# Two layers, an attention and two layers more, on 8 cores: later calls in a new order, PSUM banks laid anew, zeros in front of four pieces

## What was changed

```diff
         turn(15, 0, Q)
+        turn_p(14, 0)
+        turn_rows(13)
         turn(15, 0, K)
-        turn_p(14, 0)
+        turn(15, 1, K)
         scores(15, 0)
-        turn_rows(13)
-        turn(15, 1, K)
         down(12)
+        turn_p(14, 1)
         turn(15, 1, Q)
-        turn_p(14, 1)
+        turn_p(14, 2)
+        scores(15, 1)
+        turn_p(14, 3)
         turn_y(12)
-        scores(15, 1)
-        turn_p(14, 2)
-        turn_p(14, 3)
         values(14, 0)
         values(14, 1)
         turn_p(15, 0)
         turn_back(13)
         turn_p(15, 1)
         wo(14)
+        values(15, 0)
         to_gate(13, 0)
-        values(15, 0)
-        turn_p(15, 2)
         to_gate(13, 1)
         to_gate(13, 2)
-        turn_p(15, 3)
+        turn_p(15, 2)
+        turn_rows(14)
         to_up(13, 0)
         to_up(13, 1)
         to_up(13, 2)
-        turn_rows(14)
+        turn_p(15, 3)
         down(13)
         values(15, 1)
         turn_y(13)
+        keep_warm("HB", 14, 4)
         turn_back(14)
         wo(15)
         to_gate(14, 0)
...
         to_up(14, 2)
         turn_rows(15)
         down(14)
+        keep_warm("YT", 14, 5)
         turn_y(14)
+        keep_warm("HB", 15, 4)
         turn_back(15)
+        keep_warm("G0", 15, 5)
         to_gate(15, 0)
         to_gate(15, 1)
         to_gate(15, 2)
```

More of the change, by code:

```diff
@@ L773, in _ @@
         turn_back(0)
+        wo(1)
+        project(3, 0, V)
+        to_gate(0, 0)
         turn(2, 1, Q)
-        wo(1)
-        to_gate(0, 0)
+        turn(2, 1, K)
+        to_up(0, 0)
         to_gate(0, 1)
-        turn(2, 1, K)
-        project(3, 0, V)
         to_gate(0, 2)
         scores(2, 0)
-        to_up(0, 0)
+        scores(2, 1)
         to_up(0, 1)
         to_up(0, 2)
-        scores(2, 1)
-        turn(3, 0, K)
         turn_rows(1)
         down(0)
+        turn(3, 0, Q)
+        turn(3, 0, K)
         turn_p(2, 0)
-        turn(3, 0, Q)
         scores(3, 0)
+        project(4, 0, Q)
+        project(4, 1, Q)
         turn_p(2, 1)
-        project(4, 0, Q)
         project(4, 0, K)
-        project(4, 1, Q)
+        turn_p(2, 2)
+        turn(3, 1, Q)
+        turn_back(1)
+        turn_p(2, 3)
         project(4, 1, K)
-        turn_p(2, 2)
-        turn_p(2, 3)
         values(2, 0)
-        turn_back(1)
+        values(2, 1)
         turn(3, 1, K)
-        values(2, 1)
-        turn(3, 1, Q)
-        project(3, 1, V)
-        wo(2)
         to_gate(1, 0)
         to_gate(1, 1)
+        wo(2)
         to_gate(1, 2)
@@ L811, in _ @@
         to_up(1, 1)
+        to_up(1, 2)
+        project(3, 1, V)
+        down(1)
+        turn(4, 0, K)
+        turn(4, 0, Q)
         turn_p(3, 0)
-        to_up(1, 2)
-        turn(4, 0, K)
+        turn_p(3, 1)
         turn_rows(2)
-        turn(4, 0, Q)
-        turn_p(3, 1)
-        down(1)
         scores(4, 0)
+        turn(4, 1, Q)
         values(3, 0)
         project(4, 0, V)
-        turn(4, 1, Q)
-        turn_back(2)
-        turn(4, 1, K)
-        turn_p(3, 2)
-        project(5, 0, K)
-        turn_p(3, 3)
-        scores(4, 1)
+        turn(4, 1, K)
+        project(5, 0, K)
+        scores(4, 1)
+        turn_p(3, 2)
+        turn_p(3, 3)
+        turn_back(2)
+        project(5, 0, Q)
         values(3, 1)
-        turn_p(4, 0)
-        project(5, 0, Q)
-        project(5, 1, K)
+        to_gate(2, 0)
         project(4, 1, V)
+        project(5, 1, Q)
+        to_gate(2, 1)
         wo(3)
         project(5, 0, V)
-        to_gate(2, 0)
-        to_gate(2, 1)
         to_gate(2, 2)
+        to_up(2, 0)
         turn_rows(3)
-        to_up(2, 0)
+        turn_p(4, 0)
+        project(5, 1, K)
+        turn_p(4, 1)
         to_up(2, 1)
-        project(5, 1, Q)
         to_up(2, 2)
         down(2)
-        turn_p(4, 1)
         turn_p(4, 2)
+        project(5, 1, V)
+        values(4, 0)
         turn_p(4, 3)
-        values(4, 0)
         turn_back(3)
-        project(5, 1, V)
+        project(6, 0, Q)
         project(6, 0, K)
-        project(6, 0, Q)
+        turn(5, 0, Q)
+        project(6, 1, K)
         to_gate(3, 0)
+        turn(5, 0, K)
+        values(4, 1)
+        to_up(3, 0)
         project(6, 1, Q)
-        turn(5, 0, Q)
-        values(4, 1)
-        turn(5, 0, K)
-        project(6, 1, K)
+        to_gate(3, 1)
         turn(5, 1, K)
-        to_gate(3, 1)
         to_gate(3, 2)
+        to_up(3, 1)
         turn(5, 1, Q)
-        to_up(3, 0)
         scores(5, 0)
+        to_up(3, 2)
         scores(5, 1)
-        to_up(3, 1)
         wo(4)
-        to_up(3, 2)
         down(3)
+        turn(6, 0, Q)
         turn(6, 0, K)
-        turn(6, 0, Q)
         project(6, 0, V)
@@ L874, in _ @@
         scores(6, 0)
-        turn(6, 1, K)
-        project(6, 1, V)
-        turn_rows(4)
-        turn_p(5, 1)
-        project(7, 0, K)
-        turn(6, 1, Q)
+        turn_rows(4)
+        project(7, 0, K)
+        turn_p(5, 1)
+        project(6, 1, V)
+        turn(6, 1, Q)
+        turn(6, 1, K)
         project(7, 0, Q)
@@ L901, in _ @@
         to_up(4, 1)
+        turn_p(6, 3)
         to_up(4, 2)
-        turn_p(6, 3)
         down(4)
-        turn(7, 0, Q)
+        turn(7, 0, K)
         values(6, 1)
         turn_y(4)
-        turn(7, 0, K)
+        turn(7, 0, Q)
         project(7, 1, V)
@@ L964, in _ @@
         to_gate(7, 0)
+        to_gate(7, 1)
         project(8, 1, Q)
+        to_up(7, 0)
+        to_up(7, 1)
+        to_gate(7, 2)
         a_turn(2)
-        project(8, 1, K)
-        to_up(7, 0)
-        to_gate(7, 1)
-        to_gate(7, 2)
-        project(8, 0, V)
-        to_up(7, 1)
         turn_ln(9)
         to_up(7, 2)
+        project(8, 0, V)
+        project(8, 1, K)
         a_project(2, Q)
+        down(7)
         project(8, 1, V)
-        down(7)
         a_scores(4)
         a_scores(5)
+        project(9, 0, V)
         project(9, 0, Q)
         a_project(2, V)
+        a_turn_p(4, 0)
+        project(9, 0, K)
+        turn(8, 0, Q)
         turn_y(7)
-        project(9, 0, V)
         turn(8, 0, K)
-        a_turn_p(4, 0)
-        turn(8, 0, Q)
-        project(9, 0, K)
         a_turn_p(4, 1)
         scores(8, 0)
+        turn(8, 1, K)
         turn(8, 1, Q)
-        turn(8, 1, K)
         a_turn_p(5, 0)
+        scores(8, 1)
+        project(9, 1, Q)
         project(9, 1, K)
         a_turn_p(5, 1)
-        scores(8, 1)
         a_values(4)
-        project(9, 1, Q)
-        a_values(5)
+        project(9, 1, V)
         turn_p(8, 0)
         a_turn(3)
-        project(9, 1, V)
+        a_values(5)
         turn_p(8, 1)
+        a_project(3, Q)
+        a_project(3, V)
         turn_p(8, 2)
-        a_project(3, Q)
-        turn_p(8, 3)
-        a_project(3, V)
         values(8, 0)
         a_scores(6)
+        turn_p(8, 3)
+        turn(9, 0, K)
         turn(9, 0, Q)
-        turn(9, 0, K)
         values(8, 1)
@@ L1016, in _ @@
         turn(9, 1, K)
-        turn_ln(10)
         a_scores(7)
+        project(10, 0, Q)
+        turn_rows(8)
         a_turn_p(6, 0)
         scores(9, 1)
-        turn_rows(8)
-        project(10, 0, Q)
+        a_turn_p(7, 1)
+        a_turn_p(7, 0)
+        a_values(6)
         project(10, 0, K)
-        a_turn_p(7, 0)
-        a_turn_p(7, 1)
-        a_values(6)
         a_values(7)
@@ L1048, in _ @@
         to_up(8, 2)
-        project(11, 0, Q)
         down(8)
+        turn(10, 0, K)
+        project(11, 1, Q)
+        turn_back(9)
         turn(10, 0, Q)
-        project(11, 1, Q)
-        turn(10, 0, K)
-        turn_back(9)
         project(11, 0, V)
+        turn(10, 1, Q)
         turn(10, 1, K)
-        project(11, 1, K)
         to_gate(9, 0)
-        turn(10, 1, Q)
         to_gate(9, 1)
         to_gate(9, 2)
+        project(11, 1, K)
+        to_up(9, 0)
         scores(10, 0)
+        to_up(9, 1)
         scores(10, 1)
-        to_up(9, 0)
-        to_up(9, 1)
         to_up(9, 2)
@@ L1068, in _ @@
         down(9)
+        project(12, 0, Q)
         turn(11, 0, K)
         turn(11, 0, Q)
-        project(12, 0, Q)
         turn_p(10, 0)
         scores(11, 0)
+        turn(11, 1, Q)
+        project(11, 1, V)
+        turn_p(10, 1)
         project(12, 1, K)
-        project(11, 1, V)
-        turn(11, 1, Q)
-        turn_p(10, 1)
         project(12, 1, Q)
@@ L1085, in _ @@
         turn_p(11, 0)
+        wo(10)
+        project(12, 0, V)
+        turn_p(11, 1)
         project(13, 0, K)
-        wo(10)
-        turn_p(11, 1)
-        project(12, 0, V)
+        turn_rows(10)
         turn(12, 0, Q)
-        turn_rows(10)
         turn(12, 0, K)
@@ L1098, in _ @@
         project(12, 1, V)
-        project(13, 1, K)
         values(11, 1)
         project(13, 1, Q)
+        turn(12, 1, Q)
         turn(12, 1, K)
-        turn(12, 1, Q)
         turn_back(10)
@@ L1111, in _ @@
         to_up(10, 1)
+        turn_p(12, 0)
         to_up(10, 2)
+        turn(13, 0, Q)
         turn(13, 0, K)
-        turn_p(12, 0)
```

(538 more changed lines are left out.)

358 lines of the change are left out of this document (170 added, 188 removed), and 111 rows, old and new, of the table USERS.

## The computation

```python
def layer(x, wqkv, qs, ks, wo, lg, lb, w1, b1, w2, b2):
    q, k, v = split(shift_token(x) @ wqkv, 3)           # 8 heads of 64
    q, k = rotary_xpos(l2norm(q) * qs, l2norm(k) * ks)
    x = x + local_attention(q, k, v) @ wo               # windows of 64, look back one window
    a, g = split((layernorm(shift_token(x)) * lg + lb) @ w1 + b1, 2)
    return x + (a * gelu(g)) @ w2 + b2

def ffn(x):                                             # DEPTH = 2
    for l in range(2): x = layer(x, ...)
    return x

x = x + 0.5 * ffn(layernorm(x))
x = x + causal_attention(layernorm(x))                  # one head of 128, scores / sqrt(128)
x = x + 0.5 * ffn(layernorm(x))
```

## The kernel as it stood

| what | us |
|---|---|
| median of 3 runs (lowest, highest) | 382.05 (381.5, 417.17) |
| profiled execution, its own time | 381.72 |
| span in the profile, slowest core (all cores) | 379.9 (377.7 to 379.9) |
| TensorE (PE) busy | 354.5 (93%) |
| ScalarE (ACT) busy | 319.9 (84%) |
| VectorE (DVE) busy | 293.4 (77%) |
| GpSimd (POOL) busy | 271.4 (71%) |

### Its profile

The page is one execution under the profiler, slowest core; times in us unless marked ns, Lnnn a source line. Parts: engine busy times, 40 slices in busy tenths (PEclk is TensorE's granted clock), DMA queues, the critical chain, the costliest instruction groups (busy, mean ns, idle before and its releaser), DMA issues.

```text
span 379.9 us, 10698 instructions; the slowest of 8 cores (377.7 to 379.9 us)
## 1 busy us (share of the span) xinstructions
PE 354.5 (93%) x3852; PEld 288.2 (76%) x3856; DVE 293.4 (77%) x728; ACT 319.9 (84%) x990; POOL 271.4 (71%) x324
## 2 busy tenths in 40 slices
PE   7798899989999999999999999999999999989966
PEld 2476588768888878889877788878788788678754
DVE  3899867978588969597999947899968678874553
ACT  4658988999999999798797889979999997999511
POOL 3899999899758895942349775589999958696100
PEclk9999999999999999999999999999999999999986
DMA  7901114101012011110003010020011012030001
GB/s 173 309 37 42 30 29 98 30 3 29 16 28 57 2 32 29 29 30 3 0 2 69 3 29 2 3 64 22 2 30 37 8 30 58 0 85 16 2 3 41
DMA packets 9189, 14.38 MB, mean 38 GB/s; under 512 B 1328, under 2 KB 4016, under 8 KB 9136
## 3 DMA queue, kind: packets, MB, share of 16 engines
q1 hardware_dynamic: 9136, 13.69, 14.7%
HBM read 5.30 MB, written 0.52 MB: 15 GB/s over the span
## 4 chain that ended last, share of the span: by engine, by line
PE 45%; ACT 24%; DVE 20%; issue 7%; DMA 2%; SPq 1%; POOL 0%; ACTq 0%; DVEq 0%
ACT P L2139 12%; PE PS L534 6%; PE PS L519 5%; PE PS L547 5%; DVE SS L1279 4%; PE PS L607 3%; PE PS L485 3%; DVE T L1287 3%; PE PS L509 3%; PE PS L465 3%; PE PS L586 2%; DMA X<-in_L_attn_x_dram 2%; ACT SQ L2096 2%; DVE SIN L1297 2%; PE PS L467 2%
## 5 line engine op out<-in xcount | busy, mean ns | idle before, releaser
L2139 ACT ACTIVATE P<-PS,MX 128x128 f32<-128x128 f32 x256 | 92.7, 414 | 1.7 <-DVE MX L1313 1.6
L2756 POOL TENSOR_TENSOR T<-T,SIN 128x512 f32<-128x512 f32 x64 | 82.2, 1289 | 15.0 <-DVE SIN L1297 8.7
L2788 POOL TENSOR_TENSOR P<-P,RI 128x512 f32<-128x512 f32 x64 | 66.3, 1043 | 21.0 <-DVE RI L1319 20.9
L2778 POOL TENSOR_TENSOR T<-T,RN 128x512 f32<-128x512 f32 x64 | 66.3, 1053 | 1.0
L2139 ACT ACTIVATION_READ_ACCUMULATOR P<-PS,MX 128x1 f32 x256 | 64.2, 254 | 0.0
L1313 DVE TENSOR_REDUCE MX<-PS 128x4 f32<-128x512 f32 x64 | 43.1, 681 | 15.1 <-PE PS L509 14.9
L465 PE MATMUL PS<-WH,YH 128*128 128x512 f32 x96 | 44.5, 464 | 3.6 <-POOL WL L2740 1.2
L1279 DVE TENSOR_REDUCE SS<-SQ 128x8 f32<-128x512 f32 x64 | 42.3, 674 | 6.0 <-ACT SQ L2096 6.0
L1297 DVE TENSOR_TENSOR SIN<-PS,TAB 128x512 f32<-128x512 f32 x64 | 43.2, 680 | 3.7 <-ACT SQ L2096 2.4
L2096 ACT ACTIVATE SQ<-PS 128x512 f32<-128x512 f32 x64 | 40.3, 646 | 5.5 <-PE PS L467 3.0
L1287 DVE TENSOR_TENSOR T<-PS,TAB 128x512 f32<-128x512 f32 x64 | 43.0, 678 | 0.9 <-ACT SQ L2096 0.5
(11 more groups left out here) (132 smaller groups left out, 839.7 us busy)
## 6 DMA issues: line engine op xcount, KB each, us to landing
VP<-VP SPq DMA_DIRECT2D x60, 128.0 KB, 2.3
ROWS<-in_L_ffn_wqkv_dram SPq DMA_DIRECT2D x3, 256.0 KB, 6.6
ROWS<-in_table_dram SPq DMA_DIRECT2D x2, 384.0 KB, 9.7
ROWS<-in_L_ffn_wqkv_dram SPq DMA_DIRECT2D x1, 768.0 KB, 11.4
ROWS<-in_w_dram SPq DMA_DIRECT2D x1, 682.0 KB, 12.0
X<-in_L_attn_x_dram SPq DMA_DIRECT2D x4, 128.0 KB, 7.4
WO<-in_wo_dram SPq DMA_DIRECT2D x1, 512.0 KB, 10.5
out_dram<-X SPq DMA_DIRECT2D x4, 128.0 KB, 1.9
```

The source lines that it names most:

```text
L2139: ins = act.activation(P[:, g, p, :], PS[:, b, 128 * p:128 * p + 128], ACT.Exp, bias=MX[:, g, p:p + 1], accum_out=SM[:, g, p:p + 1])
L2756: pool.tensor_tensor(T1[:, k, :], T1[:, k, :], SIN[:, x, :], ALU.add).then_inc(added[x], 1)
L2778: pool.tensor_tensor(heads, heads, RN[:, t % 2, i, HEADS * x:HEADS * x + HEADS].unsqueeze(2).broadcast_to([128, HEADS, DH]), ALU.mult).the ...
L2788: pool.tensor_tensor(P[:, g], P[:, g], RI[:, g, :].unsqueeze(2).broadcast_to([128, NPAIR, 128]), ALU.mult).then_inc(p_scaled, 1)
```

## On the chip

Slower: a run takes 1.6% more time than it did.

| kernel | us, median | ratio to before, 95% interval |
|---|---|---|
| before | 381.94 | |
| after | 388.0 (387.22 to 388.77) | 1.0165 (1.0143 to 1.0186) |

The change made the kernel 6.1 us slower. Runs in which one die showed a lower clock are left out of all ratios, and of the medians of the experiments where they would move one by over 0.1 us. The page of after, profiled on its slowest core (core 0): the span, the busy rows, the tenths of TensorE and its granted clock, and the start of the chain that ended last.

A forecast was written before the change was run, and what follows sets the result against it. TensorE was taken to bound the kernel. From 382.05 us, minus 2.4 (clock held in the tail), plus 0.2 (cost of the zeros), minus 1.5 (new order) gave 378.3 us, range 374.2 to 382.0 us.

The forecast's parts named there:

- TensorE bounds the kernel: Whole kernel: TensorE is the limiting engine, busy for 354.48 of 380 us.
- The zeros hold the clock in the tail: Last turns: added matmuls of zeros fill TensorE's waits and keep full clock, giving back 2.4 us at 0.2 us cost.
- The new order can only win idle time: Between 90 and 350 us: of 7.2 us TensorE idle time, the reordered calls win 1.5 us net.
- The way to a slower kernel: Saturated stretches and tail: new order and shared banks add 5 us of waits, zeros outlast theirs; slower by over 2%: 0.03.

## Looking back

### Why the prediction missed

The main cause of the 6.1 us is the new order of the calls. Without the zeros, the new order and its banks took 390.1 us against 381.36, so they cost 8.7 us; the zeros alone took 379.2 us, so they gave 2.2 us back. The plan of the banks is not the cause: laid anew under the new order, with half of the bank waits gone (12.1 to 5.7 us), the kernel took 386.9 us, against 388.0 without that edit; with banks laid by the same rule the old order took 380.76 us.

- *TensorE bounds the kernel.* This held as far as it went: it is busy 93% of the span before and after. But it stood for more than it says. TensorE takes its calls in order (in the trace of the kernel after, its 3874 matmuls start in the order of its list), and ScalarE, VectorE and GpSimd, which supply its operands and empty its banks, are busy 84, 77 and 71% of the span before. A call that comes up a little before its operand stops TensorE, and the calls behind it in the list stand too (for 1.75 us at one place of that trace). The Trainium skill says in "Perfetto Trace Analysis", section "Identifying the Most-Contended Engine", that the busy share of matmuls is a poor measure of how much room TensorE has, since its instructions are pipelined. The two traces agree: the share is 93% in the faster and in the slower kernel.
- *The zeros hold the clock in the tail: 0.77 us at the last `down`, 1.7 us at the gate and up matmuls, 0.2 us lost, 2.2 us in all.* This held: 2.2 us alone, 2.1 us in the changed kernel. In its pieces, by the chains of the two traces: `down` gave back 0.64 us (2.08 to 1.44), the stretch of gate and up matmuls ahead of it 1.6 us (4.21 to 2.59), and instead of a loss of 0.2 us the first gate matmul came 0.30 us earlier. In the run of the zeros alone the granted clock was 1.00 from 360 us to the end of the span at 377.4 us. The kernel before had 0.91 from 360 to 370 us and 0.67 after that; from 369 to 375 us it stood at 0.50, the lower of TensorE's two levels (1.2 and 2.4 GHz). Up to 368 us, with the clock still at 1.00, its TensorE had waited 1.1 and 0.8 us with only two transposes between these waits; a third wait, of 1.2 us, followed. The Trainium skill, "TensorE: Matmul & The Clock Gate", section "What's actually happening", says that the clock is set by how busy the array has been recently; the runs with and without the zeros agree with it.
- *The new order can only win idle time; net 1.5 us of the 7.2 us idle between 90 and 350 us.* This is the step that failed. The sum took a share of the idle time as the likely net win, with no row behind it, and so held that the new order takes away more waits than it makes. Measured, order and banks lost 8.7 us. Between 60 and 352 us TensorE's waits for operands rose from 11.4 to 13.5 us and for banks from 8.1 to 12.1 us. The bound was not firm either: those waits of the kernel before sum to 19.5 us, twice the 9.7 us in which TensorE sat idle there, since short waits hide in the overlap of calls. The sign was wrong, and with it the forecast of 378.3 us and the upper end of its range, 382.0 us.
- *The way to a slower kernel: new waits where TensorE is saturated, and zeros that outlast their waits, 384.8 us.* The first half is what happened, with a loss of 8.7 instead of 5 us; the second half did not happen. It was named and then given little weight: the likeliest case held a gain of the order. That the change stayed within 2%, to which 0.88 was given, is luck: it did so on the other side, and only because the zeros gave their 2.2 us back.

With the calls from 185 to 290 us alone in the new order, under a bank plan with which the kernel before took 380.76 us, the kernel took 384.1 us; with those from 285 us to the end alone, 382.6 us. In the first of these, TensorE's waits for operands rose by 3.0 us and those for banks by none. So the cost is spread, and no single call carries it. Of the 8.7 us some 3 were not isolated by a run; by the traces some 2 of them lie ahead of 185 us. Nor was it separated which engine's list makes the operands late.

How such a wait arises shows at `a_turn(3)`, which turns the rows XNA. TensorE sat idle for VectorE's write of them for 0.43 us in before and for 1.21 us in after:

```profile
214.52 0.44 PE L632 MATMUL PS<-IDENT,XNA 128*128 128x128 f32 x2 [0.43 <-DVE XNA L1427]
```

```profile
218.25 0.44 PE L633 MATMUL PS<-IDENT,XNA 128*128 128x128 f32 x2 [1.21 <-DVE XNA L1432]
```

Both engines came later, but not by the same: the call ahead on TensorE ended at 217.05 us instead of 214.09, 3.0 us later, and VectorE's write of XNA at 218.19 instead of 214.47, 3.7 us later. The two calls right behind it in the new list could not have filled this wait: by the semaphores, the banks of `a_values(5)` and `turn_p(8, 1)` were read out at 218.46 and 218.24 us, after the wait and at its end. In the list of before, `a_values(5)` stands ahead of `a_turn(3)` and ran from 211.71 us on, and `project(9, 1, V)` stands behind it. In the new one they have changed sides: the projection was done at 216.6 us, and `a_values(5)`, whose bank came free only later, could not stand in.

### What to carry to other kernels

Where in-order engines that are 70 to 93% busy feed one another, the idle time of the fullest one is no forecast of what a new order wins (7.2 us were idle here, and order and banks lost 8.7); ask of each moved call when its operand is written and when its bank is read out, and expect a loss where that isn't shown. A part with its own mechanism and price, like work without a result that fills known waits and holds the clock (2.2 us here), should be timed apart from a new order: here the one hid behind the other, and alone it was a gain. Freeing a bank helps little when the call behind the wait lacks its operands: here 6.4 us less of the one wait came with 7.6 us more of the other.
